# Down projection of a tuned transformer block by seven half-size products per quad pair

### Which function is being tuned?

```python
mod = (_silu(c) @ wmod).reshape(1, 6, 1, -1)
sa, ca, ga, sb, cb, gb = (mod[:, j] for j in range(6))
...
h = _layernorm(x, axis=-1) * (1 + ca) + sa
x = x + ga * _L0_attn_ref(h, Wqkv, bqkv, Wout, bout, slopes)
h = _layernorm(x, axis=-1) * (1 + cb) + sb
x = x + gb * _L0_ffn_ref(h, gate_W_packed, gate_scales, up_W_packed, up_scales, down_W_packed, down_scales)

# _L0_ffn_ref, with Wg, Wu, Wd decoded from 4-bit codes and scales of blocks of 32
gate = jnp.einsum('th,nh->tn', xt, Wg)
up = jnp.einsum('th,nh->tn', xt, Wu)
gelu = jnp.tanh(0.7978845608028654 * (gate + 0.044715 * gate ** 3)) * gate * 0.5 + gate * 0.5
out = jnp.einsum('tn,hn->th', gelu * up, Wd)
```

### What does the change do?

- The down product of a quad pair (512 tokens by 256 hidden by 512 outputs) also takes the Winograd form: seven products of 256 tokens by 256 outputs, each in two accumulating halves (one of each quad), with copies by ScalarE from bank 4 to 5, 5 to 6, and from bank 6 to SBUF.
- GpSimd forms four sums of z's blocks per quad and four sums of the down weights per unit; z and the down weights are held as seven blocks in high and low parts.
- ScalarE's Gelu replaces Square and Tanh, and two VectorE steps per half fall away.
- TensorE's order: gate/up of the even quad, most of the previous pair's down products (`down_rest`), gate/up of the odd quad, the last half product of the previous pair and the first of this one (`down_begin`).
- The weights' high parts move ahead of the Gelu in ScalarE's order, and those of z's sums into the next quad. VectorE decodes after the z steps instead of ahead of them.
- The outer loop over chunks in TensorE's program is written out; the loop over tiles inside it stays.

The core of the diff:

```diff
+            def down_sums(w):
+                b12, b11, b22, b21, t1, t2, t3, t4 = (w[:, j * HD2:(j + 1) * HD2] for j in range(8))
+                TT(t3, b22, b12, ALU.subtract)
+                yield TT(t1, b12, b11, ALU.subtract)
+                yield TT(t2, b22, t1, ALU.subtract)
+                TT(t4, b21, t2, ALU.subtract).then_inc(ws_done, 1)
+            def z_sums():
+                (a11, a21), (a12, a22) = z32
+                s1, s2, s3, s4 = zs
+                TT(s3, a11, a21, ALU.subtract)
+                yield TT(s1, a21, a22, ALU.add)
+                yield TT(s2, s1, a11, ALU.subtract)
+                TT(s4, a12, s2, ALU.subtract).then_inc(zs_done, 1)
...
-                        unit_lo(0, UNITS - 1, wa)
+                        token_sums(NCH - 1)
                     if j == 0 and not first:
-                        unit_lo(c, UNITS - 1, ffw[par])
+                        unit_lo(c, UNITS - 1, par)
                     if i > 0 and not last:
-                        unit_lo(c + 1, i - 1, ffw[1 - par])
-                    if 0 <= i < GU and not last:
+                        unit_lo(c + 1, i - 1, 1 - par)
+                    pool.wait_ge(z_done, s * 2 + 2)
+                    if not (first and j == 0):
+                        pool.wait_ge(zlo_done, s)
+                    for ins in z_sums():
+                        link(ins)
+                    if first and j == 1:
+                        unit_lo(0, UNITS - 1, 0)
+                    if i >= 0 and not last:
                         pool.wait_ge(wf_done, c * UNITS + (UNITS + i + 1))
-                        for ins in weight_sums(wf):
-                            if first:
-                                chained(ins)
-                                continue
-                            k += 1
-                            ins.then_inc(pool_chain, 1)
-                            pool.wait_ge(pool_chain, base + k)
-                return k
+                        for ins in (weight_sums(wf) if i < GU else down_sums(wf)):
+                            link(ins)
+                return k[0]
             chunk(0, 0, first=True)
             base = chain[0]
-            per = 2 * GU
+            per = 2 * QUADS + 2 * UNITS
             with pool.Fori(0, (NF - 2) // 2) as cp:
...
+                    nc.scalar.copy(pre_part(whi_pre, part).rearrange("p (j n) -> p j n", j=BLK),
+                                   unit_f32(wf_pre, part)).then_inc(whi_done, 1)
+            def unit_hi(c, i, par, part):
+                act.wait_ge(ws_done, c * UNITS + (i + 1))
+                if i < GU:
+                    ins = nc.scalar.copy(unit_part(par, i, part, 0), unit_f32(wf, part))
+                else:
+                    b0, b1 = ((0, 4), (4, 7))[part]
+                    ins = nc.scalar.copy(dn_blocks(par, i - GU, 0, b0, b1), down_f32(wf, b0, b1))
+                ins.then_inc(whi_done, 1)
...
@@ -656,12 +747,40 @@
                 return v.rearrange("p (h n) -> p h n", h=2)
+            def z_hi_sums(s, a):
+                act.wait_ge(zs_done, s + 1)
+                nc.scalar.copy(z_blocks(a, 0, ZS1, BLK), ab[:, :]).then_inc(zhi_done, 1)
+            def z_hi(s, a):
+                act.wait_ge(z_done, s * 2 + 2)
+                for src, dst in z_pieces(a, 0):
+                    ins = nc.scalar.copy(dst, src)
+                ins.then_inc(zA_hi, 1)
+            def down_copies(t):
+                act.wait_ge(d_p1, t + 1)
+                nc.scalar.copy(B[5], B[4]).then_inc(dq_copied, 1)
+                yield
+                act.wait_ge(d_q, t + 1)
+                nc.scalar.copy(B[6], B[5]).then_inc(dv_copied, 1)
+                yield
+                act.wait_ge(d_v, t + 1)
+                nc.scalar.copy(V_sb, B[6]).then_inc(dv_saved, 1)
...
                 for j in range(QUADS):
                     s = c * QUADS + j
-                    i = j - 2
-                    start = first and j == 0
+                    t = c * NT + j // 2
+                    a = j % 2
+                    unit = None
+                    if j > 2 and not last:
+                        unit = (c + 1, j - 3, 1 - par)
+                    elif j == 0 and not first:
+                        unit = (c, UNITS - 1, par)
                     act.wait_ge(m1_mm, s + 1)
                     nc.scalar.copy(B[1], B[0]).then_inc(q_copied, 1)
...
                     nc.scalar.copy(B[2], B[1]).then_inc(v_copied, 1)
                     if first and j == 1:
                         modulate2(NCH - 1)
+                    if not (first and j == 0):
+                        z_hi_sums(s - 1, 1 - a)
                     act.wait_ge(m7_mm, s + 1)
+                    if a == 1 and not (first and j == 1):
+                        act.wait_ge(x_v, t)
                     nc.scalar.copy(V_sb, B[2]).then_inc(V_saved, 1)
+                    if unit:
+                        unit_hi(*unit, 0)
+                        unit_hi(*unit, 1)
                     for b in range(2):
                         if b == 0:
                             act.wait_ge(W_added, s + 1)
+                            if not (first and j == 0):
+                                act.wait_ge(zlo_done, s)
                         else:
                             act.wait_ge(m4_mm, s + 1)
                             act.wait_ge(V_added, s + 1)
-                        if not start:
-                            act.wait_ge(zlo_done, s * 2 + (b - 1))
-                        nc.scalar.activation(halves(T[b]), gate_of[b], ACT.Square,
-                                             scale=1.0 / W_SCALE).then_inc(sq_done, 1)
-                    for b in range(2):
-                        act.wait_ge(u_done, s * 2 + (b + 1))
-                        nc.scalar.activation(T[b], T[b], ACT.Tanh,
-                                             scale=GELU_A * GELU_B / W_SCALE).then_inc(th_done, 1)
+                        nc.scalar.activation(halves(T[b]), gate_of[b], ACT.Gelu_apprx_tanh,
+                                             scale=1.0 / W_SCALE).then_inc(th_done, 1)
                     if first and j < 2:
                         hi2(NCH - 2 + j)
-                    if first and j == 0:
+                    if first and j == 1:
+                        act.wait_ge(lt_done[1], NCH)
                         act.wait_ge(wo_mm, NCH)
-                        unit_hi(0, UNITS - 1, wa)
-                    if i >= 0 and not last:
-                        unit_hi(c + 1, i, ffw[1 - par])
-                    if not (first and j < 2):
-                        act.wait_ge(dn_mm, s * GC - GC)
-                    for b in range(2):
-                        act.wait_ge(z_done, s * 2 + (b + 1))
-                        nc.scalar.copy(zhl[:, j % 2, b, 0, :].rearrange("p (q h u) -> p h q u", q=GC, h=2),
-                                       T[b].rearrange("p (h q u) -> p h q u", h=2, q=GC)).then_inc(zhi_done, 1)
+                        for part in range(2):
+                            unit_hi(0, UNITS - 1, 0, part)
+                    if a == 0 and not (first and j == 0):
+                        if not (first and j == 2):
+                            act.wait_ge(x_c12, t - 1)
+                            act.wait_ge(x_c21, t - 1)
+                        for _ in down_copies(t - 1):
+                            pass
+                        act.wait_ge(d_a0, t)
+                    if a == 1 and not (first and j == 1):
+                        act.wait_ge(d_c21, t)
+                    z_hi(s, a)
             chunk(0, 0, first=True)
             with act.Fori(0, (NF - 2) // 2) as cp:
                 chunk(cp * 2 + 1, 1)
                 chunk(cp * 2 + 2, 0)
             chunk(NF - 1, 1, last=True)
+            z_hi_sums(NF * QUADS - 1, 1)
+            act.wait_ge(x_c12, NF * NT - 1)
+            act.wait_ge(x_c21, NF * NT - 1)
+            for _ in down_copies(NF * NT - 1):
+                pass
...
-            def accumulate(tile_no, t):
-                for q in range(GC):
-                    n = t * GC + q
-                    dve.wait_ge(dn_mm, tile_no * (2 * GC) + (GC + q + 1))
-                    V.scalar_tensor_tensor(xrow(n), B[4 + q], 1.0 / (W_SCALE * MLP_SCALE), xrow(n),
-                                           ALU.mult, ALU.add).then_inc(acc_done, 1)
+            def add_x(t, halves, dh, src, done):
+                src = src.rearrange("p (q n) -> p q n", q=2)
...
+                    src = src.unsqueeze(1).to_broadcast([P, 2, 2, HD2])
+                V.scalar_tensor_tensor(out_, src, 1.0 / (W_SCALE * MLP_SCALE), out_, ALU.mult, ALU.add).then_inc(done, 1)
             def halves(v):
                 return v.rearrange("p (h n) -> p h n", h=2)
+            def z_lo(s, a):
+                dve.wait_ge(zA_hi, s + 1)
+                for (src, lo), (_, hi) in zip(z_pieces(a, 1), z_pieces(a, 0)):
+                    V.tensor_tensor(lo, src, hi, ALU.subtract)
+            def z_lo_sums(s, a):
```

(198 more changed lines are left out.)

124 lines of the change are left out of this document (79 added, 45 removed).

### What does the profiler show before the change?

The page is one execution under the profiler, slowest core; times in us unless marked ns, Lnnn a source line. Parts: engine busy times, 40 slices in busy tenths (PEclk is TensorE's granted clock), DMA queues, the critical chain, the costliest instruction groups (busy, mean ns, idle before and its releaser), DMA issues.

```text
span 1211.2 us, 26699 instructions
## 1 busy us (share of the span) xinstructions
PE 1181.2 (98%) x10638; PEld 861.8 (71%) x10638; DVE 921.0 (76%) x1397; ACT 593.6 (49%) x1095; POOL 340.5 (28%) x395
## 2 busy tenths in 40 slices
PE   5799999999999999999999999999999999999998
PEld 4666667767777777777777777777777777777775
DVE  8978888777788578868866887688578857875555
ACT  7535565545455455444544554454445545544343
POOL 1322344433352035104410441243025203510000
PEclk9999999999999999999999999999999999999999
DMA  9400111131011011101110110011001101100001
GB/s 350 155 2 20 36 50 50 50 136 55 18 39 50 1 35 35 35 2 35 35 37 18 36 35 18 18 35 35 20 19 41 45 2 36 35 1 1 36 35 70
DMA packets 26201, 53.32 MB, mean 44 GB/s; under 512 B 2032, under 2 KB 4080, under 8 KB 25840
## 3 DMA queue, kind: packets, MB, share of 16 engines
q1 hardware_dynamic: 26096, 51.93, 12.8%
HBM read 44.06 MB, written 7.86 MB: 43 GB/s over the span
## 4 chain that ended last, share of the span: by engine, by line
PE 91%; DVE 6%; ACT 1%; issue 1%; POOL 0%; POOLq 0%; ACTq 0%
PE banks L1284 48%; PE banks L1097 13%; PE banks L1099 13%; PE banks L1098 13%; DVE mp L939 2%; PE banks L1221 1%; PE banks L1215 1%; PE banks L1089 1%; DVE wa L801 1%; PE banks L1203 0%; DVE stage L756 0%; PE banks L1084 0%; PE banks L1176 0%; DVE wb L827 0%; ACT banks L524 0%
## 5 line engine op out<-in xcount | busy, mean ns | idle before, releaser
L1284 PE MATMUL banks<-h,wa 128*128 (+1 forms) x2688 | 299.0, 273 | 0.2 <-DVE mp L1043 0.2
L1284 PE MATMUL banks<-h,wb 128*128 (+1 forms) x2688 | 298.7, 273 | 0.4 <-issue 0.4
L1284 PEld LDWEIGHTS banks<-h,wb 128*128 128x128 f16 x2688 | 262.6, 98 | 38.4 <-issue 1.4
L1284 PEld LDWEIGHTS banks<-h,wa 128*128 128x128 f16 x2688 | 262.7, 98 | 37.9 <-issue 0.7
L1031 DVE TENSOR_TENSOR banks<-banks,mp 128x512 f32<-128x512 f32 x64 | 44.7, 698 | 163.6 <-ACT mp L676 163.6
L1051 DVE TENSOR_TENSOR mp<-mp 128x512 f16<-128x512 f32 x128 | 152.7, 1219 | 3.3
L432 POOL TENSOR_TENSOR wb<-ht,wb 128x896 f16<-128x896 f32 (+1 forms) x48 | 85.1, 1794 | 137.7 <-ACT wb L596 137.7
L685 ACT ACTIVATE mp<-banks 128x512 f32<-128x512 f32 x128 | 70.9, 596 | 100.4 <-DVE banks L1033 100.4
L1036 DVE SCALAR_TENSOR_TENSOR mp<-mp,banks 128x512 f32<-128x512 f32 x128 | 82.3, 684 | 46.3 <-ACT mp L685 46.3
L393 POOL TENSOR_TENSOR ht<-ht 128x256 f32<-128x256 f32 x28 | 20.3, 726 | 304.9 <-DVE ht L869 304.9
L676 ACT COPY mp<-banks 128x512 f32<-128x512 f32 x64 | 37.5, 585 | 130.1 <-PE banks L1284 130.1
(11 more groups left out here) (164 smaller groups left out, 1822.2 us busy)
## 6 DMA issues: line engine op xcount, KB each, us to landing
stage<-codes SPq DMA_DIRECT2D x48, 256.0 KB
stage<-scales SPq DMA_DIRECT2D x48, 256.0 KB
h<-wmod SPq DMA_DIRECT2D x6, 1024.0 KB, 12.9
xs<-x SPq DMA_DIRECT2D x8, 512.0 KB, 13.0
out<-xs SPq DMA_DIRECT2D x16, 256.0 KB, 2.2
wa<-w SPq DMA_DIRECT2D x2, 1792.0 KB, 8.1
h<-wqkv SPq DMA_DIRECT2D x3, 1024.0 KB, 14.3
w<-wb SPq DMA_DIRECT2D x4, 448.0 KB, 3.1
```

The lines of the kernel that those rows point to most:

```text
L1284: ins = T_.matmul(out_, w[ws], h[hs], start=start and m == 0 and th == 0 and k == 0, stop=False, skip_group_check=True)
```

### What were the times without the change?

| What | Value |
|---|---|
| time, median of 3 runs | 1212.6 us (1212.0 to 1213.98) |
| profiled execution | 1213.03 us, its span 1211.2 us |
| PE busy | 1181.2 us (98%), 10638 matmuls |
| DVE / ACT / POOL busy | 921.0 (76%) / 593.6 (49%) / 340.5 (28%) us |
| PE's share of the chain that ended last | 91%, of it L1284 (gate/up) 48%, L1097 to L1099 (all three-matmul products) 39% |
| granted TensorE clock | 0.998 of full speed |
| stretch 500 to 620 us | PE 120.00, DVE 93.11, ACT 56.81, POOL 32.73 us busy |
| one decode on DVE (L864, L865, L867, L869) | 0.41, 0.41, 0.69, 1.22 us |

### What happened to the run time?

The kernel now needs 2.6% more time.

| | before | after |
|---|---|---|
| time, median | 1213.29 us (1212.0 to 1214.5) | 1244.75 us (1243.73 to 1245.61) |
| ratio to before, 95% interval | | 1.0259 (1.0241 to 1.0277) |
| span of the profiled execution | 1211.2 us | 1242.9 us |
| PE busy | 1181.2 us (98%) | 1156.1 us (93%) |

What follows compares the result with a forecast made beforehand. The prediction took TensorE, 98% busy, to bound the kernel: 41 us saved on down matmuls gives 1172 us, plus 16 us of pair waits and 9 us for the ends makes 1197 us, 8 in 10 between 1176 and 1228.

Steps and rivals of the forecast that it cites:

- The strongest way to slower: In every pair, busy GpSimd stretches VectorE's low parts: 1.7 us stall a pair, 1236 us in all; slower had chance 0.19.
- The saving, 41 us: Down matmuls of a quad pair on TensorE: 10.3 us become 9.0 us, 1.3 us less in each of 32 pairs.
- 3 us for the wait and the decoding: VectorE's chain after an odd quad: waiting for the weight's low part and decoding take 3 us together.
- VectorE's chain was summed to 9.6 to 11 us: VectorE's steps from odd quad's gate/up to z's split sums: 9.6 to 11 us, against 10.3 us of TensorE's other work.
- z 1.5 us (2): First part of VectorE's chain after an odd quad: about 2 us until z is ready.
- low parts 2.2 us (2): VectorE's subtractions for z's low parts, after the decoding: 2 us.
- the adds 1.3 us (1.4): VectorE's adds in the chain, ahead of the sums' low part: 1.4 us.
- the sums' low part 1.35 us (1.2 to 2.4): Last step of VectorE's chain, on z's sums before the rest of the down products: 1.2 to 2.4 us.
- 0.5 us in each of 32 pairs (16 us): Waits inside the pairs, from VectorE's chain against TensorE's cover: 0.5 us a pair, 16 us in all.
- The copy between the first and the second down product: Copy between the first and second down chain: said to come late too, with no size of its own.
- The ends, 9 us: Kernel's start and last tile, whose sums chain has no cover: 9 us together.

### Why was the prediction wrong?

The forecast was a gain of 16 us (1197 us, 8 in 10 between 1176 and 1228), and the kernel became 31 us slower, 1244.75 us. The strongest way to slower that it named, VectorE's low parts stretched by a busy GpSimd, had been priced at 1236 us with 0.19 as the chance of slower. That a busy GpSimd stretches VectorE was right, but what it stretched was the decoding, in 21 of the 32 pairs, and hardly the low parts. That its sum comes within 9 us of the measured time is in part luck: 1.7 us in each of 32 pairs stood in for 2.4 us in 21.

**Main cause.** With the new work of VectorE and GpSimd, VectorE's chain from the end of an odd quad's gate/up to the low part of z's sums grew to 11.9 us (601.02 to 612.9 us in one of them), longer than the 10.5 us for which TensorE has other work, in 21 of the 32 pairs, those in which weights are decoded. TensorE waits there for 1.4 us in most of them, and for 2.4 us in five of the seven pairs that decode down weights, which take one decoding step more. It waits again for 0.68 us at ScalarE's copy between the first and the second down product, which stands behind bank additions and Gelus that are late by the same chain. From 346 to 1182 us TensorE was idle for 48.7 us (34.0 and 12.8 us of it at these two places) where it had been idle for 0.4 us. Two things had to come together. With the decoding cut to 8 columns the kernel took 1207.88 us. With all of VectorE's work kept and only GpSimd's sums of z cut to 8 of 256 columns behind the first chunk it took 1208.74 us, and the decoding fell back to 2.8 us from 4.2 us. When in that kernel VectorE did its masking step three times (1.4 us, GpSimd untouched), it took 1239.56 us. So what counts is the length of VectorE's chain, and GpSimd's sums cost nearly all of their time by stretching it.

**The saving, 41 us: right in kind, slightly too large.** An undisturbed pair took 27.51 us against 28.70 us, 1.19 us instead of the 1.3 us forecast, 38 us over 32 pairs. With decoding and z's sums cut and ScalarE's first copy of the down products ahead of the Gelus, TensorE had no such stalls and the kernel took 1185.77 us (1210.95 us before on that chip).

**The term that failed: 3 us for the wait and the decoding.** VectorE's chain was summed to 9.6 to 11 us (its terms give 9.6 to 10.8) against the 10.3 us for which TensorE has other work, with 3 us for the wait for the weight's low part and the decoding. They took 5.8 us (602.5 to 608.3 us): 1.2 us of waiting and 4.6 us of decoding, which takes 2.75 us when GpSimd is still. The other terms held: z 1.5 us (2), low parts 2.2 us (2), the adds 1.3 us (1.4), the sums' low part 1.35 us (1.2 to 2.4). The prediction had a row of the kernel before with two of VectorE's subtractions at 3.41 us beside a busy GpSimd (1.46 us alone), but allowed for it in the low parts only. Applied to the decoding, which reads and writes SBUF and runs just when GpSimd forms z's sums, it would have given a stall in every pair with weights. So where the sum had 0.5 us in each of 32 pairs (16 us), 21 pairs lost about 2.4 us each (51 us).

The Trainium skill (SBUF — State Buffer, SBUF: two separate sides) says that VectorE and GpSimd share one pair of SBUF ports as an exclusive lock, which VectorE needs for instructions in a 2-port mode (one that uses both of its port pairs), and for those with two SBUF inputs while the GpSimd instruction reads SBUF. By that rule the last decoding step, with two SBUF inputs, contends with GpSimd's sums, the other three do if they run in a 2-port mode, and the bank additions in PSUM do not. The trace agrees: the last step went from 1225 to 1413 ns and the masking step from 694 to 1036 ns, while the bank addition took 697 ns before and 694 ns after.

**The copy between the first and the second down product: foreseen, not priced.** The prediction said that it comes late too, with no term of its own. It cost 0.68 us of idle in 19 pairs, 12.8 us. In the other two of the 21 pairs TensorE ran at the lower clock behind the first wait, and did not wait for the copy. With that copy ahead of the Gelus the kernel took 1227.13 us. Moving two adds out of VectorE's way to the low parts, though, gave nothing (1248.03 us): the first wait was halved and the second nearly tripled.

**The ends, 9 us: about right.** They cost 11 us. The last tile left TensorE idle for 5.9 us, where it had not been idle before, and four half products behind it ran at the low clock (granted 0.50, 1.2 GHz), 2.5 us more. The first chunk's start cost 2.6 us more idle.

The account of the spans, 1242.9 against 1211.2 us: −38 us of columns; +56 us idle of TensorE (81.2 against 25.3 us); about +7 us as 43 more waits each also end a pipelined run of matmuls (0.17 us each, an estimate: the pair of 29.94 us from 346.39 to 376.33 us is 2.43 us over 27.51 us with 2.08 us in two waits); about +6 us at the low clock (2.5 at the end, 1.7 in each of two pairs); +1 us behind the last matmul. That is +32 us.

Not separated: the Gelu in place of Square and Tanh, and the outer loop of TensorE written out. In the kernel before, TensorE's only idle time from 346 to 1182 us was a single 0.4 us with nothing to wait for, so the loop could not have brought more than that there. Not tried either was VectorE's old order, with the decoding ahead of the z steps instead of between them and the low parts: the run with the decoding cut shows what it costs where it now stands, not what it would cost there.

### What carries over to other kernels?

When TensorE has been kept at 98%, saving its columns also shortens the cover for everything else: sum each helper engine's chain between two of TensorE's demands, per stage, with the lengths that hold while both VectorE and GpSimd are busy on SBUF, and leave slack. Work moved to an engine that looks free (GpSimd at 28%) is paid for by its neighbour. And when one wait is shortened, look for the next one on the same chain before counting the gain: halving the wait for the low parts by reordering only moved it to the copy, while moving that copy in ScalarE's order was worth some 17 us. No run that left out no work came below the kernel before: the best of them took 1227.13 us.

### What was not expected of the hardware?

GpSimd's plain float32 additions stretch VectorE's integer masking and shifting on SBUF by half to over double (413 to 837 ns, 414 to 945 ns, 694 to 1036 ns), and are stretched themselves: its second sum of z took 906 ns where the first took 727 ns. Even decoding steps of 8 columns took 300 to 506 ns in the run that had only those, the longest of them more than the 413 ns that the same step took on 512 columns in the kernel before.

After 5.94 us without a matmul at the end, TensorE's granted clock was 0.50 (1.2 GHz) for 5.1 us and then 1.00 (2.4 GHz). The two views are the timeline and the windows of the kernel after:

```profile
1226.43 1.46 PE L1455 MATMUL banks<-hc,dec 128*128 128x256 f16 x6 [5.94 <-DVE dec L1154]
```

```profile
1226.40:1231.50 5.10, 5.07 (x24) 3.63 (x25) 1.01 (x1) 0.57 (x1) 0.00 (x0) 0.50 0.52 192
1231.50:1237.60 6.10, 6.07 (x56) 5.18 (x53) 2.29 (x4) 1.16 (x2) 0.00 (x0) 1.00 0.00 0
```

Two pairs in the middle (from 998.7 and from 1117.8 us), whose first wait was 2.4 us, also ran at a mean granted clock of 0.82 for 9.6 us, while the three others with the same wait (407.2, 525.5 and 762.1 us) kept 1.00. The windows of the first two:

```profile
998.60:1008.20 9.60, 9.53 (x72) 7.91 (x73) 5.11 (x8) 3.47 (x7) 6.69 (x7) 0.82 0.00 2
1117.70:1127.30 9.60, 9.53 (x72) 7.77 (x73) 5.08 (x8) 3.48 (x7) 6.69 (x7) 0.82 0.01 3
```
